# Six slots of three and two groups in place of eight units of two, in the first pass of a linear-attention kernel

## The edit

In periods 1 to 15 the 16 groups of a period (`m`, even for K and odd for V) and the 16 half pairs of features (`h`, two token chunks of a head pair) are dealt into six slots of 3, 3, 3, 3, 2 and 2. A slot runs its groups, then the context batches that `CTX` lists for it, then its feature half pairs, 12 or 8 matmuls. A feature batch of three halves fills six banks: four of `pF`, one of `pM`, one of `pC`. The group at position 1 of a slot goes to a `pF` bank, the others to `pM[:, 0]`. Contexts go to `pC[:, 1]`, but for two in each period that have a bank of the features. The waits follow the banks. `norm_part` deals statistics and normalising over slots.

```diff
+SLOT = (0, 3, 6, 9, 12, 14, 16)
+CTX = ((-1,), (0,), (1, 2), (3,), (4,), (5, 6))
...
+        fbank = [[pF[:, 0, :], pF[:, 1, :]], [pF[:, 2, :], pF[:, 3, :]], [pM[:, 1, :], pC[:, 0, :]]]
+        def feat_bank(h, hh):
+            j = slot_of(h)
+            i = h - SLOT[j] if SLOT[j + 1] - SLOT[j] == 3 else 2 - (h - SLOT[j])
+            return fbank[i][hh]
+        def slot_of(h):
+            return [j for j in range(6) if SLOT[j] <= h < SLOT[j + 1]][0]
+        def main_bank(t, m):
+            return fbank[0][0] if m - SLOT[slot_of(m)] == 1 else pM[:, 0, :]
+        def ctx_bank(u):
+            if u >= 8 * (NT - 1):
+                return pC[:, u % 2, :]
+            return {1: fbank[2][1], 5: fbank[0][1]}.get(u % 8, pC[:, 1, :])
...
+            def main_free(t, m):
+                g = 16 * (t - 1) + m
+                j = slot_of(m)
+                pos = m - SLOT[j]
                 if g == 0:
                     te.wait_ge(v0_out, 1)
+                elif g == 1:
+                    te.wait_ge(v0_out, 3)
+                elif pos == 0 and 1 <= j <= 4:
+                    te.wait_ge(main_out, g)
+                else:
+                    te.wait_ge(main_out, g - 1)
+                if pos == 1 and 1 <= j <= 4:
+                    te.wait_ge(kexp_done, 2 * (16 * (t - 1) + SLOT[j - 1]) + 1)
...
+            def k_feats_slot(a, j):
+                te.wait_ge(kexp_done, 2 * (16 * a + SLOT[j]))
...
+                if SLOT[j + 1] - SLOT[j] == 3:
+                    te.wait_ge(main_out, 16 * a + SLOT[j] + 2)
+                if j == 0 and a >= 1:
+                    te.wait_ge(ctx_added, 8 * (a - 1) + 6)
...
+                for h in range(SLOT[j], SLOT[j + 1]):
+                    p, th = h // 2, h % 2
...
+                    for tc in (2 * th, 2 * th + 1):
+                        for hh in range(2):
+                            mm = te.matmul(feat_bank(h, hh)[:, FD * (tc % 2):FD * (tc % 2 + 1)],
+                                           kt[a % 2][64 * hh:64 * (hh + 1), p, 128 * tc:128 * (tc + 1)],
+                                           wkf[64 * hh:64 * (hh + 1), :], start=True, stop=True)
...
+            for t in range(1, NT):
+                for j in range(6):
+                    for m in range(SLOT[j], SLOT[j + 1]):
+                        if m % 2 == 0:
+                            k_group(t, m // 2)
+                        else:
+                            v_group(t, m // 2)
+                    for c in CTX[j]:
+                        if t >= 2 or c >= 0:
+                            ctx(8 * (t - 1) + c)
+                    k_feats_slot(t - 1, j)
...
-            def norm_part(t, p):
+            def norm_part(t, j, k):
...
+                elif t == 2:
+                    if j == 0 and k < 2:
+                        stats(3, 2 + k)
...
+            for t in range(1, NT):
+                for j in range(6):
+                    for m in range(SLOT[j], SLOT[j + 1]):
+                        if m % 2 == 0:
+                            k_out(t, m // 2)
+                        else:
+                            v_out(t, m // 2)
+                        norm_part(t, j, m - SLOT[j])
+                    for c in CTX[j]:
+                        u = 8 * (t - 1) + c
+                        if u >= 0:
+                            ctx_add(u)
+                        if 8 <= u < 72:
+                            fold_add(u - 8)
```

More of the change, by code:

```diff
@@ L307, in bank, with k_group @@
                 return pM[:, g % 2, :]
-            def k_group(t, p):
-                g = g_k(t, p)
+            def main_free(t, m):
+                g = 16 * (t - 1) + m
+                j = slot_of(m)
+                pos = m - SLOT[j]
                 if g == 0:
                     te.wait_ge(v0_out, 1)
+                elif g == 1:
[6 more added lines that the diff above has]
+                    te.wait_ge(kexp_done, 2 * (16 * (t - 1) + SLOT[j - 1]) + 1)
+            def k_group(t, p):
+                if g_k(t, p) == 0:
                     te.wait_ge(tr1_dve, 2)
                     te.wait_ge(tr1_act, 2)
-                else:
-                    te.wait_ge(main_out, g - 1)
+                main_free(t, 2 * p)
                 if p == 0 and t >= 2:
@@ L319, in k_group @@
                 for dc in range(8):
-                    mm = te.matmul(bank(g), W1[:, dc, 128 * p:128 * (p + 1)], xnT[t % 4][:, dc, :],
+                    mm = te.matmul(main_bank(t, 2 * p), W1[:, dc, 128 * p:128 * (p + 1)], xnT[t % 4][:, dc, :],
                                    start=(dc == 0), stop=(dc == 7))
@@ L325, in v_group @@
                 half, tc = i // 4, i % 4
[L326 to L330, removed]
+                main_free(t, 2 * i + 1)
                 for dc in range(8):
-                    mm = te.matmul(bank(g), xnT[t % 4][:, dc, 128 * tc:128 * (tc + 1)],
+                    mm = te.matmul(main_bank(t, 2 * i + 1), xnT[t % 4][:, dc, 128 * tc:128 * (tc + 1)],
                                    W2[:, dc, 512 * half:512 * (half + 1)],
@@ L365, in o_proj @@
                 mm.then_inc(main_mm, 1)
+            def k_feats_slot(a, j):
+                te.wait_ge(kexp_done, 2 * (16 * a + SLOT[j]))
+                if a == 0 and j == 0:
+                    te.wait_ge(v0_out, 7)
+                    te.wait_ge(cstb_in, 16)
+                if SLOT[j + 1] - SLOT[j] == 3:
+                    te.wait_ge(main_out, 16 * a + SLOT[j] + 2)
+                if j == 0 and a >= 1:
+                    te.wait_ge(ctx_added, 8 * (a - 1) + 6)
+                    if a >= 2:
+                        te.wait_ge(fold_out, min(8 * (a - 1) - 2, 64))
+                for h in range(SLOT[j], SLOT[j + 1]):
+                    p, th = h // 2, h % 2
+                    if a == 0:
+                        te.wait_ge(k0_act if p % 2 else k0_dve, p // 2 + 1)
+                    else:
+                        te.wait_ge(main_out, g_k(a, p) + 1)
+                    if j == 2 and h == 8:
+                        te.wait_ge(ctx_added, 8 * a + 2)
+                        if a >= 1:
+                            te.wait_ge(fold_out, min(8 * a - 6, 64))
+                    for tc in (2 * th, 2 * th + 1):
[3 more added lines that the diff above has]
+                                           wkf[64 * hh:64 * (hh + 1), :], start=True, stop=True)
+                            if tc % 2 == 1:
+                                mm.then_inc(kfeat_mm, 1)
             def k_feats(a, p):
                 u = 8 * a + p
[L369 to L377, removed]
+                te.wait_ge(kexp_done, 4 * u)
+                te.wait_ge(main_out, max(g_k(a, p) + 1, 16 * (NT - 1)))
+                te.wait_ge(ctx_added, 8 * (a - 1) + 6)
                 for tc in range(4):
@@ L388, in ctx @@
                 te.wait_ge(kexp_done, 4 * u + 4)
[L389 to L393, removed]
+                back = 1 if u >= 8 * (NT - 1) or p in (1, 2, 5, 6) else 0
+                if u - back >= 1:
+                    te.wait_ge(ctx_added, u - back)
+                if p == 1 and u < 8 * (NT - 1):
+                    te.wait_ge(kexp_done, 2 * (16 * a + 6))
+                if u == 0:
                     te.wait_ge(v0_out, 8)
@@ L397, in ctx @@
                 f = u - 8
-                if 2 <= f < 66:
-                    te.wait_ge(fold_out, f - 1)
+                if 1 <= f - back and f < 66:
+                    te.wait_ge(fold_out, f - back)
                 for hh in range(2):
@@ L403, in ctx @@
                         for tc in range(4):
-                            mm = te.matmul(pC[:, u % 2, 65 * r:65 * (r + 1)],
+                            mm = te.matmul(ctx_bank(u)[:, 65 * r:65 * (r + 1)],
                                            fp[u % 2][:, 2 * hh + tc // 2,
@@ L413, in ctx @@
                         te.wait_ge(cst32_in, 16)
-                    mm = te.matmul(pC[:, u % 2, 260:388], vrT[:, 128 * dc:128 * (dc + 1)],
+                    mm = te.matmul(ctx_bank(u)[:, 260:388], vrT[:, 128 * dc:128 * (dc + 1)],
                                    ctT[:, 128 * j:128 * (j + 1)], start=True, stop=True)
@@ L493, in _ @@
                         mm.then_inc(v0_mm, 1)
[L494 to L508, removed]
+            for t in range(1, NT):
[9 more added lines that the diff above has]
+                    k_feats_slot(t - 1, j)
+            te.wait_ge(wq_in, 128)
+            for p in range(NP):
+                q_group(0, p)
+                if p >= 1:
+                    q_group(1, p - 1)
+                ctx(8 * (NT - 1) + p - 1)
+                k_feats(NT - 1, p)
             for u in range(8 * NT + LAG):
@@ L558, in normalise @@
                                  rstd[n % 2][:, tc:tc + 1], ALU.subtract, ALU.mult).then_inc(xn_ready, 1)
-            def norm_part(t, p):
+            def norm_part(t, j, k):
                 if t == 1:
[L562 to L565, removed]
+                    if j in (1, 2) and k < 2:
+                        stats(2, 2 * (j - 1) + k)
```

(68 more changed lines are left out.)

## What the kernel has to compute

```python
xn = layernorm(x)                                  # x: 8 x 8192 x 1024, f32
q, k, v = xn @ Wq + bq, xn @ Wk + bk, xn @ Wv + bv # 16 heads of 64
q_prime = exp(q @ wq_feat)                         # 64 -> 256 features for each head
k_prime = exp(k @ wk_feat)
k_sum   = k_prime.sum(tokens)
context = einsum('bnhf,bnhd->bhfd', k_prime, v)
out     = q_prime @ context / (q_prime @ k_sum + 1e-6)
y = x + (out @ Wproj + bproj) + (xn @ W.T + b + (xn @ V_r) @ C.T)
```

## The kernel as it stood

| | before |
|---|---|
| measured time, median of 3 | 1437.12 us (1436.76 to 1439.61) |
| the profiled execution: its time, its span | 1435.9 us, 1434.4 us |
| TensorE (PE) busy | 1414.2 us, 99% |
| VectorE (DVE) busy | 697.8 us, 49% |
| ScalarE (ACT) busy | 550.1 us, 38% |
| TensorE busy from 100 to 400 us, inside pass 1 | 300.00 of 300.00 us |
| granted TensorE clock, all cores | 1.000 |
| K groups (L320), V groups (L332), busy | 228.0 us, 226.8 us |
| K features (L380), contexts (L404), busy | 78.1 us, 83.2 us |

### One profiled run, no edit

One profiled execution on the slowest core, in us unless ns is written; L12 is line 12 of the kernel. 1 busy time (PEld: TensorE's weight loads), 2 busy tenths in 40 slices (PEclk: granted clock), 3 DMA queues, 4 the chain that ended last, 5 costly groups with the idle time before them and its releaser, 6 DMA issues.

```text
span 1434.4 us, 30339 instructions; the slowest of 8 cores (1431.6 to 1434.4 us)
## 1 busy us (share of the span) xinstructions
PE 1414.2 (99%) x10884; PEld 686.8 (48%) x10884; DVE 697.8 (49%) x1475; ACT 550.1 (38%) x1081; POOL 53.5 (4%) x85
## 2 busy tenths in 40 slices
PE   6999999999999999999999999999999999999999
PEld 3455555555555555554444444444444444444444
DVE  4567666666655554335344444443443443443432
ACT  2344444444444444447233233233333333333430
POOL 3000000000100000010000000000000000000000
PEclk9999999999999999999999999999999999999999
DMA  9946454455743311072253554356255435524542
GB/s 194 259 119 174 122 129 129 127 127 128 170 115 89 90 31 31 2 177 60 60 155 93 122 147 140 75 148 156 82 138 141 127 94 140 162 59 122 148 145 88
DMA packets 174258, 172.54 MB, mean 120 GB/s; under 512 B 132897, under 2 KB 133025, under 8 KB 171042
## 3 DMA queue, kind: packets, MB, share of 16 engines
q1 hardware_dynamic: 151954, 94.43, 26.6%
q0 software_dynamic: 22160, 76.19, 19.2%
HBM read 102.06 MB, written 46.14 MB: 103 GB/s over the span
## 4 chain that ended last, share of the span: by engine, by line
PE 96%; DMA 2%; DVE 1%; issue 0%; ACT 0%; SPq 0%; DVEq 0%; ACTq 0%; POOLq 0%
PE pM L363 15%; PE pM L353 15%; PE pM L343 15%; PE pM L320 15%; PE pM L332 14%; PE pC L442 5%; PE pF L427 5%; PE pF L380 5%; PE pC L404 4%; DMA xt<-x 2%; PE pF L489 0%; DMA W<-wk 0%; ACT fp L788 0%; PE pC L414 0%; PE pC L489 0%
## 5 line engine op out<-in xcount | busy, mean ns | idle before, releaser
L799 ACT ACTIVATE fp<-pF 128x512 bf16<-128x512 f32 x512 | 264.7, 604 | 478.8 <-PE pF L427 478.8
L788 ACT ACTIVATE fp<-pF 128x512 bf16<-128x512 f32 x512 | 264.6, 604 | 299.4 <-PE pF L380 299.4
L681 DVE SCALAR_TENSOR_TENSOR osb<-pM,bsum,xt 128x512 f32<-128x512 f32 x128 | 96.1, 751 | 334.4 <-PE pM L363 334.4
L363 PE MATMUL pM<-W 128*128 128x512 bf16 x1024 | 241.9, 379 | 0.0
L320 PE MATMUL pM<-xnT,W 128*128 128x512 bf16 x960 | 228.0, 380 | 0.3 <-DVE kt L605 0.3
L332 PE MATMUL pM<-W,xnT 128*128 128x512 bf16 x960 | 226.8, 379 | 0.0
L353 PE MATMUL pM<-xnT,W 128*128 128x512 bf16 x832 | 196.5, 379 | 0.0
L343 PE MATMUL pM<-xnT,W 128*128 128x512 bf16 x832 | 195.3, 379 | 0.0
L605 DVE TENSOR_SCALAR kt<-pM,cst_sb 128x512 bf16<-128x512 f32 x120 | 90.1, 751 | 179.1 <-PE pM L320 179.0
L363 PEld LDWEIGHTS pM<-W 128*128 128x128 bf16 x1024 | 100.2, 98 | 120.8
L332 PEld LDWEIGHTS pM<-W,xnT 128*128 128x128 bf16 x960 | 93.9, 98 | 113.3 <-issue 0.3
(11 more groups left out here) (83 smaller groups left out, 704.6 us busy)
## 6 DMA issues: line engine op xcount, KB each, us to landing
xt<-xT POOLq DMA_DIRECT2D x16, 2048.0 KB, 14.7
outT<-osb SPq DMA_DIRECT2D x128, 256.0 KB, 2.2
xt<-x POOLq DMA_DIRECT2D x14, 2048.0 KB, 13.0
xn_scratch<-xnT SPq DMA_DIRECT2D x12, 1024.0 KB, 4.9
xnT<-xn_scratch SPq DMA_DIRECT2D x9, 1024.0 KB, 6.5
xt<-x SPq DMA_DIRECT2D x8, 512.0 KB, 9.0
osb<-wffnT POOLq DMA_DIRECT2D x16, 256.0 KB, 3.8
VX<-xn_scratch SPq DMA_DIRECT2D x3, 1024.0 KB, 6.4
```

The costliest lines, as they stand in the source:

```text
L363: mm = te.matmul(bank(g), W1[:, hc, 128 * p:128 * (p + 1)], yT[s % 2][:, hc, :], start=False, stop=(hc == 7))
L681: ve.scalar_tensor_tensor(osb[:, k % 3, :], pM[:, g % 2, :], bsum[:, p:p + 1], xr[s % 2][:, p, :], ALU.add, ALU.add).then_inc(main_out, 1)
L788: ac.activation(fp[u % 2][:, korder[k], :], pF[:, korder[k], :], AF.Exp).then_inc(kexp_done, 1)
L799: ac.activation(fp[u % 2][:, qorder[k], :], pF[:, qorder[k], :], AF.Exp).then_inc(qexp_done, 1)
```

## Forecast, written ahead of the run

TensorE was taken to bound the kernel, never idle from 100 to 400 us. 1437.1 + 13.3 (slot 0 waits) + 1 (period 2) - 4.5 (fewer batches) = 1446.9, shaded to 1446 us; range 1441 to 1450.

## Timing with the edit

The kernel now needs 1.2% more time.

The changed kernel takes 1454.83 us, the kernel before 1437.12: ratio 1.0119, with a 95% interval of 1.0107 to 1.0131. One of the five runs of each kernel was slow (1595.8 and 1563.5 us, one die at a lower clock), and the ratio compares the other four, whose medians are 1454.0 and 1436.9. The forecast was 1446 us with a range of 1441 to 1450: the direction was right, the size half of what came.

What follows compares the result with a forecast made beforehand.

Steps and rivals of the forecast that it cites:

- the other slots hidden: Outside slot 0, the eviction the next group needs takes 1.1 us against 1.3 of context and features: nothing added.
- removed pair of batches: Pass 1, 30 context-and-feature batch pairs fewer: 0.15 us saved for each, at most 0.26; 4.5 us in all, at most 7.8.
- The way to the other side: Whole kernel: each removed pair saves 0.5 us (15 us), slot 0's wait costs only 0.8 (11 us): 1433 us; faster 0.06.

## Review

### Why the prediction had the direction right and the size wrong

**Main cause, confirmed.** The forecast said that TensorE would stop in slot 0, because the first feature batch needs the bank of the V group at position 1, and VectorE may evict that group only after the last context batch of tile t-2, which stands directly ahead of the features. It does, in 14 periods. With the V wait relaxed to the contexts that read the overwritten heads, and nothing else changed, the kernel took 1434.0 us in place of 1454.8, and the way through pass 1 shrank by 19.2 us. The stop is worth more than the whole loss against the kernel before (1437.1 us).

**The step that failed: the price of one stop.** The idle time of TensorE at one such stop was put at 0.95 us: 0.18 from the context batch to the eviction, 0.69 of eviction, and under 0.1 for the signal back. Measured are 1.33: 0.17, 0.69 and 0.47. The first two terms came from rows and held. The third was guessed. The matmul did not follow the wait that held TensorE; three more waits stood between, already met, and TensorE's queue took 0.106 us for each. With the eviction's wait put behind the others the stop shrank by 0.32 us a period and the kernel took 1450.1 us. The stop was 1.33 us in 13 periods and 1.23 in period 2, 18.5 us in place of 13.3: the missing 5.2 us are more than half of the 8.8 by which the forecast fell short.

**A stop that was left out.** The forecast looked only at evictions of groups and called the other slots hidden. In slot 2 the third feature half needs the bank of the first of two contexts; its addition stands behind a 0.75 us eviction on VectorE, and the batch takes 0.94 us for 0.76. With the addition put first that half started as usual, and 0.17 us stood ahead of the next group instead: it moves, and isn't saved. Some 0.17 us in each of 14 periods are 2.4 us.

**Period 1, also left out.** It takes 37.54 us against 36.55, with the relaxed V wait too. The changed kernel runs three groups in a row, and the third needs the bank of the first. In period 1 VectorE is still busy with the V groups of tile 0 (L666) when that bank has to be evicted:

```profile
53.67 1.89 PE L366 MATMUL pF<-W,xnT 128*128 128x512 bf16 x8
54.30 1.28 DVE L666 TENSOR_TENSOR VX<-pC,bvb 128x512 bf16<-128x512 f32 x2
55.50 0.74 DVE L676 TENSOR_SCALAR kt<-pM,cst_sb 128x512 bf16<-128x512 f32 x1
56.38 1.89 PE L358 MATMUL pM<-xnT,W 128*128 128x512 bf16 x8 [0.82 <-DVE kt L676]
```

The third group starts 2.71 us after the second where 1.73 is the rule, so 0.98 us go there. In the kernel before a feature batch stood between the groups, and the same wait was 0.28 us. The features of slot 2 take 1.23 us in period 1, as statistics stand ahead of the addition that they wait for; with the addition put first they take 0.92.

**Period 2.** The statistics between the V and the K eviction of slot 0 cost 0.87 us, for about 1 forecast. But the first context batch of period 2 came 0.64 us late in the kernel before, behind ScalarE's exponential, and that is gone, which nobody counted.

**The saving was larger than forecast.** Each removed pair of batches was put at 0.15 us, 4.5 in all. An ordinary period without its two stops is 0.42 us shorter (37.80 - 1.33 - 0.18 = 36.29 against 36.71), so it was 0.21 us for each pair and 6.3 us over 15 periods. The forecast left open whether the 0.14 us that a context batch takes beyond its columns are fixed. A second context in the same batch adds 0.47 us to 0.59, so about 0.12 are. They go with the step into the 64-row features and not with the contexts: with the last context batch moved between two groups, that batch took 0.49 us, and the group then ahead of the features 1.82 in place of 1.73. Another 0.12 us lie between the features and the group behind them (0.54 us for four pairs of matmuls, 0.76 for six). So one feature batch less saves both, and merging contexts alone would save some 0.02; the last is read from timelines, and no run merged contexts alone. The Trainium skill, in "TensorEngine Tiling (Array Packing)" under Key Properties, says that changing the tiling mode drains TensorE. The trace agrees: about 0.1 us go on either side of the 64-row work between 128-row work.

**The sum.** For pass 1 the forecast had 13.3 + 1 - 4.5 = 9.8 us more; measured are 16.5. The stops of slot 0 add 5.2 to it, slot 2 2.4, period 1 about 1.3 (0.98 and the longer wait of slot 2), and the larger saving takes off 1.8 and period 2 0.8: 16.1 of the 16.5 us.

**The clock.** Pass 1 is 16.5 us longer on cores at full clock, and the rest is as long as before; the measured times differ by 17.7. In the profiled execution two cores fell to a granted clock of 1.2 GHz for 3.4 us in period 2, after two idle stretches of 1.16 and 0.80 us, and took 1.8 us more than the rest; these were the two slowest cores. The other six had the same idle stretches and kept 2.4 GHz. With the eviction's wait put last, one core of eight fell at the same place; in the profiled executions of the three kernels whose slot 0 has no stop none fell in pass 1. In two of the four compared runs the slowest core shows a mean clock of 0.999, and these two runs are the longer ones. Why some cores fall and others don't is open.

**The way to the other side** named a saving of 0.5 us for each pair. It was 0.21, and the stop cost 1.33 us and not 0.8, so this never came near; but with the stop gone the six slots do beat the eight units, by 0.2% (0.1 to 0.3%).

### What to carry to other kernels

A wait on an engine with slack costs nothing until somebody needs what stands behind it. When a buffer gets a second user, list all waits of the instruction that frees it, and ask whether one of them is released by the very engine that will now wait. Such a wait may be stricter than the data: here a wait for eight batches where four read the overwritten half cost 19 us.

Price a stop from releaser to first instruction, and put the wait that comes last directly ahead of the work, with those already met in front of it.

### What the runs showed of the hardware

- A wait instruction that is already met costs TensorE's queue 0.106 us once the queue has nothing ahead (four in a row at 516.137, 516.243, 516.349 and 516.455). In unbroken work the same waits cost nothing that the batch times show: 0.54 and 0.76 us for eight and twelve feature matmuls in the undisturbed slots.
- From the end of an eviction to the matmul that waits for it with no other wait behind, it took 0.15 us (509.65 to 509.80, and 513.57 to 513.72 in another run).
- Going from 128-row work into the 64-row features costs about 0.1 us: a context batch of 65-column matmuls takes 0.59 us ahead of features and 0.49 ahead of a group, a group 1.82 us ahead of features and 1.73 ahead of other 128-row work. Going back costs 0.12 (0.54 and 0.76 us for four and six pairs). Two contexts in one batch took 1.06 us.
- The granted clock fell to 1.2 GHz for 3.4 us on two of eight cores that had all been idle for the same 1.95 us in 3.5.
